# Unread products of 512 columns in the empty gaps of TensorE in a tridiagonalization

**Trace summary.** How to read it: one execution, slowest core, us unless ns; L and a number is a source line. 1 busy time by engine, 2 the same in 40 slices (tenths; PEclk the granted TensorE clock), 3 DMA queues, 4 the chain that set the end, 5 groups by cost and what they waited for, 6 DMA issues and landing times. The chain is left out here.

```text
span 2017.3 us, 28216 instructions
## 1 busy us (share of the span) xinstructions
PE 1772.8 (88%) x6999; PEld 1120.4 (56%) x6999; DVE 1321.7 (66%) x5422; ACT 929.8 (46%) x2523; POOL 319.0 (16%) x732
## 2 busy tenths in 40 slices
PE   7999999994766688799966999999999768999998
PEld 5777777772322244332354777777767654555554
DVE  5666665558888879797487888883165584444443
ACT  3673555442733333323222666666666633333322
POOL 1222222220000000000010333333333010000000
PEclk6555777556877799899957999999999876999999
DMA  5000000000000000000000000000000000000000
GB/s 173 1 1 1 1 1 1 1 1 0 0 0 0 0 0 0 0 0 0 30 13 0 1 0 0 0 0 0 0 1 1 1 1 0 11 11 21 10 10 21
DMA packets 14558, 16.04 MB, mean 8 GB/s; under 512 B 1780, under 2 KB 11768, under 8 KB 13816
## 3 DMA queue, kind: packets, MB, share of 16 engines
q1 hardware_dynamic: 14456, 14.95, 2.7%
HBM read 10.75 MB, written 4.19 MB: 7 GB/s over the span
## 5 line engine op out<-in xcount | busy, mean ns | idle before, releaser
L1319 PE MATMUL psum<-wide,Wih 128*128 128x512 f32 (+1 forms) x504 | 325.5, 764 | 118.2 <-DVE win_o L1373 60.1
L1592 PEld LDWEIGHTS psum<-Whh,hT 128*128 128x128 f32 x2048 | 248.3, 192 | 61.7 <-issue 55.4
L1592 PE MATMUL psum<-Whh,hT 128*128 128x128 f32 x2048 | 249.3, 275 | 0.0
L1575 PE MATMUL psum<-wide,Wih 128*128 (+1 forms) x516 | 242.7, 593 | 1.1 <-PEq L1499 1.1
L1319 PEld LDWEIGHTS psum<-wide,Wih 128*128 128x128 f32 x504 | 105.3, 213 | 248.8 <-issue 103.0
L1623 ACT ACTIVATE scaled<-psum,weight 128x128 f32<-128x128 f32 x512 | 145.9, 369 | 125.3 <-PE psum L1592 125.2
L1644 POOL TENSOR_TENSOR total<-total,scaled 128x512 f32<-128x512 f32 x112 | 143.2, 1279 | 244.2 <-ACT scaled L1623 244.2
L233 PE MATMUL psum<-tab 128*128 128x256 f32 x312 | 174.8, 663 | 0.0
L1609 ACT ACTIVATE hT<-psum,b 128x512 f32<-128x512 f32 x258 | 167.7, 696 | 6.9 <-PE psum L1575 5.7
L1322 PE MATMUL psum<-win_o,Whh 128*128 128x512 f32 (+1 forms) x288 | 139.2, 566 | 0.0
L1771 PEld LDWEIGHTS psum<-lstm_state,lstm_V 128*128 128x128 f32 x768 | 99.4, 196 | 68.6 <-DVE lstm_state L1843 55.3
(11 more groups left out here) (545 smaller groups left out, 3237.1 us busy)
## 6 DMA issues: line engine op xcount, KB each, us to landing
out<-x SPq DMA_DIRECT2D x16, 256.0 KB, 3.4
tab<-in_tables SPq DMA_DIRECT2D x1, 1378.5 KB, 6.0
Wih<-in_Wih SPq DMA_DIRECT2D x1, 1024.0 KB, 4.9
Whh<-in_Whh SPq DMA_DIRECT2D x1, 1024.0 KB, 7.1
Wih<-in_W SPq DMA_DIRECT2D x1, 1024.0 KB, 5.9
Whh<-in_W SPq DMA_DIRECT2D x1, 1024.0 KB, 7.9
L_gnn_Wg<-in_L_gnn_Wg SPq DMA_DIRECT2D x2, 64.0 KB, 5.3
L_gnn_W<-in_L_gnn_W SPq DMA_DIRECT2D x2, 64.0 KB, 3.2
```

Source lines behind the costliest of these rows:

```text
L1319: mm = T.matmul(bank[4 * j + gate][:, 0:cols], wih[:, w], at(p, batches, count, i * 2 + j, s), start=True, stop=s == 0)
L1575: T.matmul(bank[2 * (n % 2) + c][:, :], prm["W1"][:, e * HIDDEN + c * N:e * HIDDEN + (c + 1) * N], xnT[:, bass.ds(g, 1), :].rearrange("p a ...
L1592: mm = T.matmul(bank[4 + e % 2][:, at], hT[e % 2][c][:, at], prm["W2"][:, w:w + DIM], start=c == 0, stop=c == 1)
```

**Timings so far.**

- median of three runs: 2018.5 us
- profiled execution, its own time: 2019.06 us
- span of the profiled execution: 2017.3 us
- mean granted TensorE clock, whole span: 0.836
- TensorE busy: 1772.8 us (88%)
- `busy` products (L233), 128x256 f32: 312 instructions, 17.6 to 461.0 us
- granted clock by slices of 50.4 us, first ten, in tenths: 6 5 5 5 7 7 7 5 5 6
- the same, TensorE busy, first ten, in tenths: 7 9 9 9 9 9 9 9 9 4

**Reference program.**

```python
# first graph network (its products of x are computed beside the tridiagonalization)
h = relu(einsum('ts,bsh->bth', adj, x @ Wg0 + bg0))
h = relu(einsum('ts,bsh->bth', adj, h @ Wg1 + bg1))
...
# second graph network
L_norm = d_inv_sqrt[:, None] * (diag(deg) - A) * d_inv_sqrt[None, :]
_, U = eigh(L_norm)
agg = einsum('mn,bnd->bmd', U.T, features)
h = relu(agg @ W1 + b1)
out = h @ W2 + b2
return einsum('nm,bmd->bnd', U, out)
```

**Modification.** Every empty gap now holds an unread product of GW = 512 columns where it held one of 256 columns, and in steps 0 to 3 a second one of 512 columns stands in part 0, ahead of y. Nothing else is changed; products of the first graph network and all waits stay.

```diff
     YB = bank[2]
-    AFTER = 256
     early = early_layers(sb)
...
             for t in range(STEPS):
                 if not early.products(pe, t, 0):
-                    busy(256)
+                    busy(GW)
+                if t < 4:
+                    busy(GW)
                 if t < STEPS - 1:
                     pe.wait_ge(s["qx_ready"], t + 1)
                     T.matmul(YB[:, 0:1], minusA[:], col(QX), start=True, stop=True).then_inc(s["y_ready"], 1)
                 if not early.products(pe, t, 1):
-                    busy(AFTER)
+                    busy(GW)
```

**Forecast.** The prediction took a chain of 126 dependent steps, their length set by TensorE's clock, to bound the kernel where the change acts. Terms of +8, -26 and -34 us gave about -52 us: 1966 us, range 1942 to 2002 us.

**Outcome.** The kernel now needs 2.7% less time.

The changed kernel took 1964.55 us, the median of four runs (1955.95, 1957.42, 1971.67 and 1971.87 us), against 2017.18 us for the kernel before, the median of four runs. The ratio is 0.9731, with a 95% interval of 0.9692 to 0.9769. Run again later, four more runs took 1955.64 to 1957.06 us (ratio 0.9697, 0.9664 to 0.9730), so six of eight runs lie at 1956 to 1957 us.

What follows compares the result with a forecast made beforehand.

Steps and rivals of the forecast that it cites:

- Steps 4 to 59: Tridiagonalization, steps 4 to 60 in the prediction: at the high clock 3.0 us each, about 194 to 168 us, -26 us.
- The last 66 steps: End of the tridiagonalization: 236 us, or 185 us wholly at 2.4 GHz; two thirds of the 51 us taken, -34 us.
- The first four steps: Start of the tridiagonalization: three wide products each raise the clock within two steps; about 22 us instead of 14, +8 us.
- Behind the stage: Code behind the tridiagonalization: nothing changes.
- The way to the other side: Tridiagonalization: clock doesn't hold, two thirds of steps at 1.2 GHz and 5.07 us, about 2080 us; slower given 0.11.

**Why the prediction was right, and which terms were off.**

**The main cause.** The time fell from 2017.2 to 1964.6 us because TensorE's clock is at 2.4 GHz for most of the tridiagonalization, where it was at 1.2 GHz for most of it: the mean granted clock of the stage went from 0.59 (17.8 to 459.7 us) to 0.95 (17.0 to 393.8 us). In the profiled executions the granted clock between 17 and 182 us (steps 0 to about 53) went from 0.50 to 1.00, and between 200 and 393 us from 0.69 to 0.92; the stage ended 66 us earlier. A step is a chain between VectorE, ScalarE and TensorE, and at the high clock it takes 2.94 us where it took 3.34 us (step of 96 columns, no other work in the gaps). What makes the difference to the clock here is the width of the unread products: with 512 columns in the first four steps alone and 256 in the empty gaps behind them, the clock fell two to three steps later, stayed low up to 212 us, and the kernel took 2012.0 us (2018.3 us for the kernel before, timed beside it). With 512 columns in every empty gap and no second wide product in the first four steps it took 1955.1 us. The page "TensorE: Matmul & The Clock Gate" of the Trainium skill, section "What's actually happening", describes two states there, 1.2 and 2.4 GHz, and has activity release the throttle; the trace agrees with the two levels, with 0.50 and 1.00 and nothing between in its 1 us windows away from the edges.

**Steps 4 to 59: predicted 194 to 168 us, a gain of 26; measured 192.5 to 169.4 us, a gain of 23.** The assumption of a wholly high clock and of 3.0 us a step held up to step 53, which takes 4.5 us because TensorE waits about 1.5 us in it for VectorE; behind it the clock fell in the profiled execution, but not in the changed kernel's second trace, which has the same wait. The prediction took 2.86 us for a step at the high clock with 512 columns in both gaps, from a step of the trace before. One of that step's two gaps held 256 columns and not 512:

```profile
226.84 0.65 PE L233 MATMUL psum<-tab 128*128 128x256 f32 x2
```

No row of the trace before showed what that step costs with both gaps wide. The changed kernel did: 2.94 us at 96 columns of the row.

**The last 66 steps: predicted 236 to 202 us, a gain of 34; measured over 65 of them 235.6 to 194.5 us, a gain of 41.** The prediction took two thirds of the possible gain because products of a single row stand in some gaps and the clock had fallen near them. The cause is borne out and its size was too large. With those products replaced by products of 128 rows (which leaves the biases out), no drop was left between 200 and 379 us, the same steps took 181.4 us, and the kernel took 1941.8 us. So the products of a single row cost 13 us of this part in the profiled execution, not the 17 us that were taken off, and the step at a steadily high clock is 2.79 us, as the prediction had it. The 13 us are one draw: in five traces of kernels that are alike in these 65 steps the clock fell three to nine times after step 55, and the steps took 189 to 196 us. The prediction had the clock fall before the change mostly soon after a gap of 256 columns. In that trace all 13 falls after step 55 began 1.2 to 2.0 us after a product of a single row started and 2.5 to 4.6 us after one of 256 columns, so the first stood nearer; but both occur in every four steps, and no run took the one out and left the other. What the wide gaps changed most is how long the clock stayed low after a fall: 3 to 7 us, where it had stayed low for up to 31 us and, at the end, to behind the stage.

**The first four steps: predicted 8 us longer; measured 0.6 us shorter. This is the step that missed.** The prediction took for granted that step 0 finds the low clock, as in the trace before, and that it takes two steps at some 7 us to raise it. In the changed kernel's trace step 0 found the high clock and each step took 3.3 us. Whether the wide products held it there is not shown: in the trace before it had fallen at 16.6 us, almost 1 us ahead of the first product in a gap, and in all five traces of kernels with the warm-up products ahead of the stage and 512 columns in step 0 it stayed high. With the warm-up products ahead of the stage taken out, so that step 0 did find it low, one step took 6.10 us and the next 3.25 us. Even then the four steps took 16.0 us, not 22: one slow step and not two, and 3.3 us and not 4 for the others. The doubled products themselves are the loss: without them the four steps took 12.1 us from the high clock (kernel 1955.1 us) and 13.8 us from the low one (kernel 1954.2 us).

**Behind the stage: predicted no change; measured 2.7 us longer** in the profiled execution, in code that is the same; the changed kernel run again had 1560.4 us there, and kernels with other edits ahead of it or in this stage had 1556 to 1559 us. Its mean granted clock there is 0.90 in both traces, against 0.91 in the others, but it is 0.90 in the kernel before too, which took 1557.5 us. Why the changed kernel had the longest is not settled.

**The sum.** The prediction was -52 us and 1966 us. The median of the first four runs was 1964.6 us, but the profiled one gained 63 us, and six of eight runs lie at 1956 to 1957 us. Against those the forecast is 9 to 10 us too high. The profiled 63 us are the predicted 52, plus 8.6 of the first four steps, 7 of the last part and 1.2 ahead of the stage, less 3 of the middle and 2.7 behind. That the median fell so near to 1966 us owes something to the two runs at 1972 us, which no trace explains.

**The way to the other side**, most steps at the low clock with wide products at 5.07 us each, did not come about. A wide product at the low clock does make a step of 4.6 to 5 us, but with such products the state also ended within one or two steps: in the changed kernel the stretches after step 55 lasted 3 to 7 us. The 2080 us given for this way was mis-added as well: two thirds of 126 steps at 5.07 us and the rest at 2.9 us make 548 us where the stage took 442 us, an estimate of about 2124 us.

**What to carry to other kernels.**

Where TensorE is in a latency-bound chain, read the granted clock of the stage and not its busy share: 25.00 of 25.00 us busy stood beside a clock of 0.50. Unread products that fill the gaps as wide as they can at the high clock without delaying the next product can be worth more than they cost; price them at the low clock too, and try whether a heavier start is needed, as here it only cost 1 to 2 us. Once the clock is high, look at what stands in front of each fall: after step 55 it was real work of a single row here, as long as a full product.

**What the runs showed of the hardware that was not expected.**

- A product that contracts over one row (1.12 us for 512 columns) let the clock fall, and one of 128 rows (1.10 us) in its place did not: six and nine stretches at 0.50 after step 55 in two traces of the changed kernel, none with the latter. It does not do so each time: 32 such products stand in the stage, and a third trace with them, without the warm-up and doubled products, had three falls. Nor is a fall always so close behind one: with 256 columns in the gaps from step 4 on, or without the doubled products alone, three falls began 2.8 to 3.2 us after the last product of a single row had started. Whether it is the rows or the data in them was not tried apart. The page "TensorE: Matmul & The Clock Gate" of the Trainium skill, section "Step-by-step: what each phase is for", has the loading of weights take its time from the columns and not from the rows; the trace nearly agrees, with 182 ns for a weight load of one row and 192 ns for one of 128 rows in its place, both of 128 columns, while the clock tells the two products apart.
- The clock fell without a long wait of TensorE. With gaps of 256 columns it fell where the engine's waits were 0.53 and 0.43 us in a step of 3.02 us. The same page of the Trainium skill, section "HAM oscillation — how this bites in real kernels", puts the falls in a kernel of its own down to TensorE's waits for DMA between bursts of products. In this trace the fall at 38 us came without such a wait, and for this kernel the measurement decides.
- The granted clock reads 1.00 from the start of every trace, also where the products are slow. In the kernel without warm-up products it read 1.00 from 17 to 22 us while four instructions of 512 columns took 3.62 us, against 1.88 us a step later. Before its first change in a trace, the clock is to be read from the lengths of known products.
